# The product that makes the dynamic kernels: high and low halves stacked on 83 contraction lines, one fp32r pass in place of fp32 products of 19 lines

**Profiler page.** The page is one execution under the profiler, slowest core; times in us unless marked ns, Lnnn a source line. Parts: engine busy times, 40 slices in busy tenths (PEclk is TensorE's granted clock), DMA queues, the critical chain, the costliest instruction groups (busy, mean ns, idle before and its releaser), DMA issues.

```text
span 3608.1 us, 60228 instructions
## 1 busy us (share of the span) xinstructions
PE 3491.4 (97%) x18688; PEld 2787.4 (77%) x18688; DVE 2531.3 (70%) x5365; ACT 2108.8 (58%) x3559; POOL 965.9 (27%) x1039
## 2 busy tenths in 40 slices
PE   5799999999999999999999999999999999999996
PEld 4677877777877778877778777778777778777785
DVE  7666777776777777777677777767777767676642
ACT  4365555675555665655655556655556655556654
POOL 2033222232222232222332222332222322222323
PEclk9899999999999999999999999999999999999998
DMA  5567767677767677767677777677676677676666
GB/s 122 147 190 189 191 183 181 204 198 191 184 183 192 193 186 195 188 186 195 187 187 191 192 180 202 195 190 191 175 189 198 193 193 189 179 197 190 167 156 157
DMA packets 317577, 666.88 MB, mean 185 GB/s; under 512 B 58863, under 2 KB 288242, under 8 KB 288645
## 3 DMA queue, kind: packets, MB, share of 16 engines
q1 hardware_dynamic: 317317, 663.34, 68.9%
HBM read 355.00 MB, written 308.28 MB: 184 GB/s over the span
## 4 chain that ended last, share of the span: by engine, by line
PE 88%; issue 6%; DVE 4%; DMA 1%; DVEq 0%; POOL 0%; ACT 0%; SPq 0%; POOLq 0%; ACTq 0%
PE pb L853 15%; PE pb L855 15%; PE pb L854 15%; PE pd L853 7%; PE pd L855 7%; PE pd L854 7%; PE pac L853 7%; PE pac L854 6%; PE pac L855 6%; PE pac L927 2%; DVE x1b L764 1%; PE pac L862 1%; PE ps L920 1%; DMA big<-x 0%; DVE big L774 0%
## 5 line engine op out<-in xcount | busy, mean ns | idle before, releaser
L407 POOL TENSOR_TENSOR hl<-un,hl 128x384 f16<-128x384 f32 x1024 | 938.3, 916 | 2562.9 <-ACT hl L432 2559.8
L432 ACT ACTIVATE hl<-un 128x384 f16<-128x384 f32 x1024 | 539.1, 526 | 433.3 <-PE pb L855 363.2
L428 ACT ACTIVATE un<-big,b_t,s_t 128x384 f32<-128x384 f32 x1024 | 709.8, 693 | 15.4 <-DMA big<-x_rows 15.4
L853 PE MATMUL pb<-fh,dynh 128*128 128x480 f32 (+3 forms) x1440 | 543.7, 378 | 0.0
L854 PE MATMUL pb<-fl,dynh 128*128 128x480 f32 (+3 forms) x1440 | 541.0, 376 | 0.0
L855 PE MATMUL pb<-fh,dynl 128*128 128x480 f32 (+3 forms) x1440 | 540.7, 375 | 0.0
L774 DVE SCALAR_TENSOR_TENSOR big<-pd,kout,big 96x768 f32<-96x768 f32 x256 | 258.8, 1011 | 383.8 <-PE pd L855 383.8
L853 PE MATMUL pd<-hl,k_h 128*96 128x376 f16 (+1 forms) x1536 | 508.9, 331 | 18.1 <-POOL hl L407 18.1
L774 DVE SCALAR_TENSOR_TENSOR big<-pb,kout,big 96x768 f32<-96x768 f32 x256 | 258.8, 1011 | 355.1 <-PE pb L855 355.1
L854 PE MATMUL pd<-hl,k_h 128*96 128x376 f16 (+1 forms) x1536 | 506.7, 330 | 0.0
L853 PE MATMUL pb<-hl,k_h 128*96 128x376 f16 (+1 forms) x1536 | 506.7, 330 | 0.0
(11 more groups left out here) (115 smaller groups left out, 5243.4 us busy)
## 6 DMA issues: line engine op xcount, KB each, us to landing
big<-x SPq DMA_DIRECT2D x128, 1152.0 KB, 9.8
x_rows<-x1b SPq DMA_DIRECT2D x128, 1152.0 KB, 5.6
big<-x_rows SPq DMA_DIRECT2D x128, 1152.0 KB, 12.6
out<-big SPq DMA_DIRECT2D x128, 1152.0 KB, 6.2
big<-x_rows SPq DMA_DIRECT2D x256, 192.0 KB, 13.1
x_rows<-mrow SPq DMA_DIRECT2D x64, 96.0 KB, 1.9
big<-kt SPq DMA_DIRECT2D x4, 288.0 KB, 10.7
big<-kt SPq DMA_DIRECT2D x2, 192.0 KB, 11.1
```

What stands on the lines that cost most here:

```text
L407: pool.tensor_tensor(hl[:, g % HL_RING, 1, :, 1:W + 1], un[:, g % U_RING], hl[:, g % HL_RING, 0, :, 1:W + 1], ALU.subtract).then_inc(hl_lo, 1)
L428: act.activation(un[:, g % U_RING], t_slot(g // GQ)[:, g % GQ], ACT.Identity, bias=b_t[:, g:g + 1], scale=s_t[:, g:g + 1]).then_inc(u_done, 1)
L432: act.activation(hl[:, g % HL_RING, 0, :, 1:W + 1], un[:, g % U_RING], ACT.Copy).then_inc(hl_hi, 1)
L853: pe.matmul(acc, high_w, high_x, start=start, stop=False)
```

**Timings so far.**

| | before |
|---|---|
| time, median of 3 runs | 3608.88 us (3607.25 to 3609.89) |
| profiled execution: time, span | 3609.87 us, 3608.1 us |
| granted TensorE clock, mean | 0.992 |
| busy: TensorE matmul, weight load | 97%, 77% |
| busy: VectorE, ScalarE, GpSimd | 70%, 58%, 27% |
| chain that ended last: TensorE, issue, VectorE | 88%, 6%, 4% |
| fp32 products of `dyn_kernels`: records, busy, mean | 192, 72.5 us, 511 ns |
| ScalarE waiting for them | 31.7 us in 32 waits |

**Computes.**

```python
def _L0_conv_ref(x, Wc, bc, Wkk, bkk, Wck, bck, b_ad, Wf, bf):      # x: (32, 512, 48, 48) after a group norm
    f = relu(einsum('oc,nchw->nohw', Wc, x) + bc)                    # 1x1, 512 -> 128
    gk1 = relu(mean(x, axis=(2, 3)) @ Wc.T + bc)
    g_kern = (gk1[:, :, None] * Wkk + bkk).reshape(N, 128, 3, 3)
    xm = x.reshape(N, C, 3, 16, 3, 16).max(axis=(3, 5))
    sk = relu(einsum('oc,nckl->nokl', Wc, xm) + bc)
    gs = stack([g_kern, sk], axis=2)
    dynW = relu(einsum('oj,ncjkl->nockl', Wck, gs) + bck)            # a 3x3 kernel of 128 x 128 for each image
    y = conv3x3(f, dynW) + b_ad                                      # image by image, padding 1
    return einsum('oc,nchw->nohw', Wf, y) + bf                       # 1x1, 128 -> 512

x = x + _L0_conv_ref(_gn(x), ...)
x = x + grouped_conv3x3(_gn(x), kernels)                             # 32 groups of 16 channels
```

**Patch.** The gates and the table of taps are split into a high half, rounded to fp32r, and a low half. The contraction lines of one product hold all three terms: lines 0 to 17 the high gates, 32 to 49 the low gates, 64 to 81 the high gates again; against them the table's high half twice (lines 0 to 63) and its low half from line 64. Lines 18 and 82 are ones and carry the bias; the lines between hold ones against zeros. Each of the three banks then takes one fp32r product of 83 lines. Two ScalarE copies write the high gates, one VectorE subtraction (`gate_low`, after output 11) the low ones, and `dyn_rows` splits the table once at the start. The loaded table first lies in `x1b`. Some small tiles are packed closer to make room.

```diff
+GATE_LOW_AT = 11
+STACK = 2 * 32 + GATES + 1
-        wrow = sb("dyn_rows", [P, TAPS * CM])
+        wrow = sb("dyn_rows", [P, TAPS * CM], F32R)
+        gater = sb("gater", [P, CM], F32R)
@@ act, gate_rows(n)
+                act.wait_ge(gates_done, n + 1)
+                act.activation(gater[0:GATES, :], gates[0:GATES, :], ACT.Copy).then_inc(gates_hi, 1)
+                act.activation(gater[64:64 + GATES, :], gates[0:GATES, :], ACT.Copy).then_inc(gates_hi, 1)
@@ vec
+            def dyn_rows():
+                vec.wait_ge(const_in, CONSTS * 16)
+                vec.tensor_copy(wrow[0:STACK, :], wrow_once[0:STACK, :]).then_inc(rows_hi, 1)
+                vec.wait_ge(rows_hi, 1)
+                vec.tensor_tensor(wrow[64:STACK, :], wrow_once[64:STACK, :], f32(wrow[64:STACK, :]), ALU.subtract).then_inc(rows_done, 1)
+            def gate_low(n):
+                vec.wait_ge(gates_hi, 2 * n + 1)
+                vec.tensor_tensor(gater[32:32 + GATES, :], gates[0:GATES, :], f32(gater[0:GATES, :]), ALU.subtract).then_inc(gates_lo, 1)
@@ vec, step
+                        if r == GATE_LOW_AT:
+                            gate_low(n + 1)
                         if r == DYN_LOW_AT:
                             dyn_low(n + 1)
@@ vec, start
             constants()
+            dyn_rows()
             for i in range(3):
                 prep_scaled(0, i)
             for i in range(AHEAD):
                 x_low(0, 0, i)
+            gate_low(0)
             dyn_low(0)
@@ pe, dyn_kernels(n)
-                pe.wait_ge(gates_done, n + 1)
+                pe.wait_ge(gates_hi, 2 * n + 2)
+                pe.wait_ge(gates_lo, n + 1)
+                if isinstance(n, int) and n == 0:
+                    pe.wait_ge(rows_done, 1)
                 for i in range(C_BANKS):
-                    ins = pe.matmul(dyn_acc[:, i, :], gates[0:GATES + 1, :], wrow[0:GATES + 1, i * 3 * CM:(i + 1) * 3 * CM],
+                    ins = pe.matmul(dyn_acc[:, i, :], gater[0:STACK, :], wrow[0:STACK, i * 3 * CM:(i + 1) * 3 * CM],
                                     start=True, stop=True)
```

More of the change, by code:

```diff
@@ L149, in build @@
         mx = sb("mx", [P, Q, TAPS])
-        negm = sb("negm", [P, Q])
         va = sb("va", [P, 6, Q])
         sums = sb("sums", [P, Q, OR_])
-        nmean = sb("nmean", [P, Q])
-        cen = sb("cen", [P, Q])
-        m2 = sb("m2", [P, Q])
+        by_chunk = sb("by_chunk", [P, 4, Q])
+        negm, nmean, cen, m2 = (by_chunk[:, i, :] for i in range(4))
         vb = sb("vb", [P, 5, Q])
         spread = sb("spread", [P, 2, Q, GQ])
-        vt = sb("vt", [P, 5, G])
+        vt = sb("vt", [P, 2, G])
         s_t = sb("s_t", [P, G])
@@ L188, in build @@
         gates_done = sem("gates_done")
+        gates_hi = sem("gates_hi")
+        gates_lo = sem("gates_lo")
+        rows_hi = sem("rows_hi")
+        rows_done = sem("rows_done")
         dyn_mm = sem("dyn_mm")
@@ L230, in build @@
         bc_rows = x1b[:, 0, 0, 0:2 * CM].rearrange("p (a m) -> p a m", a=2)
+        wrow_once = x1b[:, 0].rearrange("p k m -> p (k m)")[:, 2 * CM:(2 + TAPS) * CM]
         wf_once = wcs[:, :, :].rearrange("p a b -> p (a b)")
@@ L358, in _ @@
             sp.wait_ge(vec_const, 1)
-            for dst, src in ((wc[:, :, :], wct), (wf_once, wft), (wrow[0:GATES + 1, :], wrow_in), (kks[0:GATES, :], kks_in),
+            for dst, src in ((wc[:, :, :], wct), (wf_once, wft), (wrow_once[0:STACK, :], wrow_in), (kks[0:GATES, :], kks_in),
                              (gates[32:33, :], bc.rearrange("(a p) -> a p", a=1)),
@@ L561, in memsets @@
                 vec.memset(gates[:, :], 1.0)
+                vec.memset(f32(gater[:, :]), 1.0)
                 vec.memset(f32(bmat[:, :]), 0.0)
@@ L999 @@
     wck = np.asarray(L0_conv_Wck)
-    wrow = np.zeros((GATES + 1, TAPS, CM), np.float32)
-    for k in range(TAPS):
-        wrow[k, k] = wck[:, 1]
-        wrow[TAPS + k, k] = wck[:, 0]
-    wrow[GATES] = np.asarray(L0_conv_bck)
+    wrow = np.zeros((STACK, TAPS, CM), np.float32)
+    for at in (0, 32, 64):
+        for k in range(TAPS):
+            wrow[at + k, k] = wck[:, 1]
+            wrow[at + TAPS + k, k] = wck[:, 0]
+        if at != 32:
+            wrow[at + GATES] = np.asarray(L0_conv_bck)
     laid_out = {
@@ L1009 @@
         "kks": kks,
-        "wrow": wrow.reshape(GATES + 1, TAPS * CM),
+        "wrow": wrow.reshape(STACK, TAPS * CM),
         "b_ad": np.asarray(L0_conv_b_ad),
```

**Predicted.** TensorE, busy 97% of the span, was taken to set the pace per image. 3608.9 - 45 (1.45 us over 31 images) + 4.5 at the start = 3568 us, with 3556 to 3592 in 8 cases of 10.

**Effect.** Faster: a run takes 1.3% less time than it did.

The kernel with the change took 3562.51 us, median of 4 runs (3561.74 to 3563.76), against 3608.23 us for the kernel before (4 runs, 3607.25 to 3609.89): ratio 0.9873, 95% interval 0.9856 to 0.9890, so 45.7 us or 1.3% faster. The profiled execution took 3561.74 us with a span of 3560.0 us, 48.1 us shorter than the span before.

The account below looks back on a forecast made before the run.

Parts of the forecast that it names:

- TensorE sets the pace, so a microsecond off the product is a microsecond off the period.: Whole image loop: TensorE, busy 97% of the span with 88% of the wait chain, sets the pace per image.
- 0.5 us of matmuls and 0.25 for the change of operand remain of 2.2, a saving of 1.45.: Product between group pairs 12 and 13: 2.2 us an image falls by 1.45, over 31 images 45 us.
- the second term: Product between pairs 12 and 13: 0.25 us allowed for the change of operand, beside 0.5 us for three fp32r matmuls.
- The new ScalarE and VectorE work passes off the path.: Loop, ahead of the product: two ScalarE copies and one VectorE subtraction, a chain under 1 us, fit into 2.2 us.
- The gain could be absorbed in the first 1x1 stage, where VectorE has no slack.: 1x1 stage: early TensorE waits for low halves, whole gain absorbed, only start-up remains, 3613 us; no separate chance given.
- The start costs 4.5 us.: Start: table passes (estimate 2.5 us) and image 0's low gates behind five low halves delay the first convolution matmul 4.5 us.
- The sum 45 - 4.5: Whole kernel: loop saving of 45 us less 4.5 us at the start, from 3608.9 to 3568 us.

**Why the prediction was right.**

The main cause of the gain is that each of the three products runs in fp32r instead of fp32. Between the kernel inputs (the matmuls ahead of group pair 12 that feed the gates) and pair 13, the first behind the product, an image took 6.54 us with the fp32 product of 19 lines and 4.84 with the fp32r product of 83. Crossing the two properties, by running fp32 on 83 lines and fp32r on 19, splits these 1.70 us: the type gives 1.41 us with either number of lines, the 83 lines give 0.28 us with either type. In a full run fp32 on 83 lines took 3607.8 us, no faster than the kernel before (its period was 0.30 us shorter, its start 7.2 us longer), and the fp32 product of 19 lines put back into the changed kernel took 3617.7 us, with the old period (109.32 against 109.30). The stacking has its part in that one pass does for all three terms: with the fp32r product issued three times for each bank the kernel took 3591.2 us, and each pass more cost TensorE 0.18 us an image and bank.

Each bank's fp32 product left two records, and records inside a bank started 0.32 us apart, so a bank took 0.64 us, against 0.17 to 0.18 from one fp32r product to the next. The Trainium skill, page "FP8 and Floating Point Precision", section "TensorE Precision Notes", gives four passes for true FP32; the spacing comes near it, with a factor of 3.7.

Point by point:

- **TensorE sets the pace, so a microsecond off the product is a microsecond off the period.** Right in size: TensorE saved 1.70 us an image there and the period fell by 1.61. Between the two lie two effects that the prediction did not have, +0.30 and -0.24 us an image; that they nearly cancel is luck.
- **0.5 us of matmuls and 0.25 for the change of operand remain of 2.2, a saving of 1.45.** Right mechanism, the second term wrong, and with it the saving, which was 1.69. From the last matmul ahead of the product to the first behind it took 0.70 us, which is 0.5 over the 0.17 that two neighbours stand apart anyway: no allowance is left. The 83-line product follows its neighbours without a gap, while an fp32r product of 19 lines in its place had 0.29 us without a weight load ahead of it and 0.25 behind. Part of such a pause passes while the matmul before still runs; from start to start the two add 0.28. In the kernel before, these edges were part of the 2.2 us read as the fp32 product's price: 0.28 of it was the price of its 19 lines.
- **The new ScalarE and VectorE work passes off the path.** Right for the chain that feeds the product: gates, copies and low gates end at 1641.89 and TensorE comes at 1643.20. Wrong behind it: the copies push all of ScalarE's next work back by 0.8 us (its next high half of x starts 1.19 us behind the affine map's start, 0.40 before) while TensorE comes 1.7 us earlier, and TensorE waits 0.50 us for GpSimd in group pair 15, the last of the image, which makes the stretch from pair 13 to the next image 0.30 longer. With the copies on VectorE this stretch went from 9.41 to 9.08 us. With the slow product back the wait was gone as well, so it takes both, a later ScalarE and an earlier TensorE.
- **The gain could be absorbed in the first 1x1 stage, where VectorE has no slack.** It went the other way: that stage became 0.24 us shorter. Its one wait, 0.29 us for a low half, had its cause 16 us earlier, where two low halves met GpSimd's subtractions and took 2.42 us for 1.33. After the change they ran ahead of GpSimd. That this is the cause, and not the new wait in pair 15 that gives VectorE time, is shown by runs without that wait: with the pair of low halves at 1.97 us in all 28 images (the product issued three times, or the copies on VectorE) the stage took 13.63 us, with the pair at 2.41 on average (fp32 on 83 or on 19 lines) 13.87. A change of the order in time of two engines thus gave back most of what the copies took.
- **The start costs 4.5 us.** 4.29 measured, but the parts were off and made up for each other. 2.5 us were for the two VectorE passes over the table and, by what is left, 2 for the product's place behind the low halves of x. The passes took 0.75 and 1.35 us; with the low gates made first the first stage started 2.8 us sooner, so the place cost 2.8 and all the rest together 1.5. In the one total measured none of the 2.8 us showed.

The sum 45 - 4.5 was 40.5 us; measured are 45.7 in the medians, 48.1 in the profiled spans. Of the 7.6 us that the spans have more, 4.5 are the 28 images of the loop at 0.16 us each (1.61 for 1.45), and 2.5 are the three images around it, which gave 6.9 us where 1.45 each would give 4.4.

**What to carry to other kernels.**

A small product between large ones is priced from start to start across its neighbours, not by its own records: type, number of passes and the gaps at its edges count separately, and the gaps differed between 19 and 83 contraction lines. The 83 lines cost no more per column than 19 here, so three terms of a split product with few lines belong in one stacked pass. When TensorE gets faster at one place, look at the next places where it meets the other engines: the side work that was free while it was slow may be what it then waits for.

**What was not expected of the hardware.**

- A product of 19 lines is slower than one of 83 of the same type among products of 128 lines: 0.28 us for going in and out, in fp32 and in fp32r alike; the matmul records themselves differ by 7 ns (332 and 339).
- VectorE's subtraction with two SBUF inputs took 0.70 us alone and 1.15 and 1.34 us beside GpSimd subtractions, each ending 0.51 us behind one of them, and the delay surfaced as a TensorE wait 16 us later.
- The first image behind a loop is not the same as those in it: 111.06 us before, 108.36 after, 118.16 with the copies on VectorE, against periods of 109.3, 107.7 and 107.4. In the last case 5.8 us of it were a standstill of VectorE that no wait explains. This image ate the whole gain of a change that the 28 images in the loop show clearly.
